# Moving the second normalisation of a token tile from ScalarE to VectorE in a conv and mixture-of-experts block

**Profiler page.** One profiled execution on the slowest core, in us unless ns is written; L12 is line 12 of the kernel. 1 busy time (PEld: TensorE's weight loads), 2 busy tenths in 40 slices (PEclk: granted clock), 3 DMA queues, 4 the chain that ended last, 5 costly groups with the idle time before them and its releaser, 6 DMA issues.

```text
span 474.0 us, 7474 instructions
## 1 busy us (share of the span) xinstructions
PE 390.9 (82%) x1939; PEld 319.0 (67%) x1940; DVE 240.4 (51%) x535; ACT 193.5 (41%) x318; POOL 202.2 (43%) x262
## 2 busy tenths in 40 slices
PE   1333339988899949899999699999999999999981
PEld 1232238767677848788887487788787887777860
DVE  4759742658434523333359625646447654664330
ACT  2568433674476223345310044515343434353110
POOL 4567273054733355348840348341624152416110
PEclk9999999999899979999999899999999999999996
DMA  8800010101111153112243316964736682643100
GB/s 281 342 1 1 0 46 22 46 0 46 45 44 46 44 183 129 66 46 90 89 157 111 112 28 253 327 242 134 257 114 229 243 278 93 229 155 116 53 22 26
DMA packets 15885, 56.23 MB, mean 119 GB/s; under 512 B 2607, under 2 KB 2607, under 8 KB 12400
## 3 DMA queue, kind: packets, MB, share of 16 engines
q1 hardware_dynamic: 10976, 40.93, 24.0%
q0 software_dynamic: 4880, 14.95, 9.4%
HBM read 43.28 MB, written 13.63 MB: 120 GB/s over the span
## 4 chain that ended last, share of the span: by engine, by line
PE 66%; DVE 9%; POOL 7%; issue 7%; ACT 4%; DMA 2%; DVEq 2%; SPq 0%; POOLq 0%; ACTq 0%
PE GU L1481 38%; PE YHX L1481 17%; PE YHX L1473 3%; PE YHX L1466 3%; PE YHX L1510 2%; DMA x_sb<-x_tok 1%; POOL w_parts L452 1%; DVEq L314 1%; DVE hidden L1070 1%; ACT scratch L658 1%; POOL roots L434 1%; DVE xT L1055 1%; POOL gates L481 1%; POOL gates L479 1%; DMA tiles<-xn_d,tokidx 1%
## 5 line engine op out<-in xcount | busy, mean ns | idle before, releaser
L1481 PE MATMUL GU<-w_parts,xT 128*128 (+1 forms) x864 | 221.3, 406 | 3.4 <-issue 2.7
L1481 PEld LDWEIGHTS GU<-w_parts,xT 128*128 128x128 f32 x864 | 161.8, 193 | 41.0 <-issue 8.9
L1481 PE MATMUL YHX<-w_parts,hT 128*128 (+1 forms) x432 | 107.8, 398 | 1.8 <-DVE hT L1064 1.7
L1481 PEld LDWEIGHTS YHX<-w_parts,hT 128*128 128x128 f32 x432 | 78.7, 188 | 17.9 <-issue 2.6
L585 POOL DMA_INDIRECT out<-x_sb,scatidx x20 | 28.8, 1439 | 103.8 <-DVE x_sb L1323 99.5
L735 ACT ACTIVATE hT<-YHX 128x512 fp32r<-128x512 f32 x36 | 21.5, 597 | 108.9 <-PE YHX L1473 108.9
L1064 DVE TENSOR_TENSOR hT<-YHX,hT 128x512 fp32r<-128x512 f32 x36 | 24.8, 689 | 76.3 <-ACT hT L735 76.2
L1070 DVE TENSOR_TENSOR hidden<-hidden,GU 128x512 f32<-128x512 f32 x36 | 24.7, 687 | 60.4 <-issue 41.2
L725 ACT ACTIVATE xT<-YHX 128x512 fp32r<-128x512 f32 x37 | 22.1, 597 | 77.1 <-PE YHX L1466 76.8
L1318 DVE TENSOR_TENSOR w_parts<-w_raw,w_parts 128x2048 f32 x19 | 43.5, 2290 | 7.2 <-ACT w_parts L825 3.8
L825 ACT ACTIVATE w_parts<-w_raw 128x2048 f32 (+1 forms) x21 | 39.5, 1913 | 0.9 <-DMA w_raw<-weights 0.8
(11 more groups left out here) (233 smaller groups left out, 446.0 us busy)
## 6 DMA issues: line engine op xcount, KB each, us to landing
w_raw<-weights SPq DMA_DIRECT2D x27, 1024.0 KB, 5.7
xn_d<-tiles SPq DMA_DIRECT2D x16, 256.0 KB, 2.0
z_d<-x_sb SPq DMA_DIRECT2D x16, 256.0 KB
x_sb<-x_tok SPq DMA_DIRECT2D x7, 512.0 KB, 12.8
x_sb<-x_tok SPq DMA_DIRECT2D x2, 256.0 KB, 2.8
tiles<-xn_d,tokidx POOLq DMA_INDIRECT x21
x_sb<-z_d,tokidx POOLq DMA_INDIRECT x20, 5.6
out<-x_sb,scatidx POOLq DMA_INDIRECT x20
```

The costliest lines, as they stand in the source:

```text
L1481: last = pe.matmul(dst, left[:, lp, kc, :], wset(q, k, wp, kc), start=(i == 0), stop=(i == 3 * KC - 1))
```

**Starting point.**

| | before |
|---|---|
| median of 3 runs | 476.07 us |
| profiled execution, its own time | 475.92 us |
| its span | 474.0 us |
| granted TensorE clock, mean | 0.977 |
| PE busy | 390.9 us (82%) |
| DVE busy | 240.4 us (51%) |
| POOL busy | 202.2 us (43%) |
| ACT busy | 193.5 us (41%) |
| L719, `norm_x` on ACT, x16 | 13.0 us, mean 812 ns |

**Computes.**

```python
x = x + conv_ref(ln_c(x))                # a gate per batch and channel times the normalised x
t = to_tokens(x)
t = t + ffn_ref(ln_t(t))                 # ln_t: (t - mean) / sqrt(var + 1e-5), over 512 channels
x = from_tokens(t)

def conv_ref(x, ...):                    # per (batch, channel): mean, max, std over 256 positions
    u = stack([mean, mx, std], -1)
    med = median(u over channels and the three statistics)      # one per batch
    z = einsum((u - med) ** 3, cfc_w) * bn_w / sqrt(1 + 1e-5) + bn_b
    return x * sigmoid(z)

def ffn_ref(x, ...):                     # 8 experts, top 1, and a shared expert
    logits = x @ router_w.T
    out = sum_e dense_w[:, e] * glu(x, w1[e], v1[e], w2[e])
    return out + glu(x, shared_gate.T, shared_up.T, shared_down.T)
```

**Patch.** For tiles 3 and up GpSimd stops after the reciprocal root and no longer computes the shift. ScalarE no longer runs `norm_x` in the loop. VectorE runs the normalisation in one instruction, subtract the mean and multiply by the root, behind `add_shared(n)` and ahead of the end-of-step piece of the search and of `keep_logits`. Tiles 0 to 2, which are normalised before the loop, stay as they were.

```diff
 def rstd_tile(t):                                   # GpSimd
     own(pool.tensor_tensor(r, x1_mv[:, u, 1:2], eps[:, 0:1], ALU.add))
+    if t >= 3:
+        pool.tensor_tensor(r, r, powers[:, 0, 0:1], ALU.pow).then_inc(rstd_b, 1)
+        return
     own(pool.tensor_tensor(r, r, powers[:, 0, 0:1], ALU.pow))
     pool.tensor_scalar(x1_shift[:, u:u + 1], x1_mv[:, u, 0:1], -1.0, r, ALU.mult, ALU.mult).then_inc(rstd_b, 1)
...
     before(n, END)                                  # ScalarE, loop
-    for t in GATED_AT.get(n, ()):
-        norm_x(t)
...
+def norm_on_dve(t):                                 # VectorE
+    u = t % RING
+    dve.wait_ge(rstd_b, t + 1)
+    dve.tensor_scalar(tiles[:, u, :], x_sb[:, t, :], x1_mv[:, u, 0:1], x1_rstd[:, u:u + 1],
+                      ALU.subtract, ALU.mult).then_inc(xn_ready, 1)
...
     add_shared(n)                                   # VectorE, loop
+    for t in GATED_AT.get(n, ()):
+        norm_on_dve(t)
     before(n, END)
```

**Estimate beforehand.** The prediction took TensorE to bound the shared expert's stage. Two exposed passes (0.7 to 1.4 us) less 0.5 us for the shift gave +0.2 to +0.9 us; it took +0.5 us: 476.5 us, range 475.2 to 477.8 us.

**After the run.** Slower: a run takes 0.69% more time than it did.

The changed kernel took 478.14 us (median of 9 runs, 476.18 to 480.32), the kernel before 475.54 us (9 runs, 472.17 to 477.07). The ratio of the means (478.37 to 475.11 us) is 1.0069, 95% interval [1.0036, 1.0101]: slower by 3.3 us, between 1.7 and 4.8. The profiled execution of the changed kernel took 478.14 us, its span is 476.2 us against 474.0 us. VectorE is busy 248.8 us (240.4 before), ScalarE 183.4 us (193.5), GpSimd 199.6 us (202.2), TensorE 392.4 us (390.9).

The account below looks back on a forecast made before the run.

Parts of the forecast that it names:

- the pass takes 0.35 to 0.69 us: VectorE's added pass: up to 0.69 us, like the same-shaped addition; about half possible, as it has no PSUM operand.
- it is exposed in step 4 by its own length: Behind the addition at 145.38 us, before the comparison releasing the count on TensorE: moved back 0.35 to 0.69 us.
- it is exposed in step 5 by its own length, and no more: Behind the addition at 156.71 us, before the diagonal releasing the spread on TensorE: moved back 0.35 to 0.69 us.
- nothing need be counted for the pass that ScalarE loses: Shared expert's steps: ScalarE loses a pass per tile, TensorE is not waiting for it, nothing counted.
- the pass is hidden in the other steps: Most steps: the added pass is hidden; in one, VectorE sits idle 3.81 us after the logits at 212.07 us.
- dropping the shift gives 0.5 us back at the gates: GpSimd's 0.26 us shift stands twice on the chain ahead of the gates, at 119.87 and 169.73 us: 0.5 us back.
- The way to the slow side that was named: VectorE reaches the pass before GpSimd has the root: a further 0.5 us in each exposed step, 478.0 us in all.
- nothing changes after this stage: After the stage of the shared expert, the change was said to alter nothing.
- The forecast of 0.5 us: Whole kernel: the net slowdown taken, +0.5 us, from a sum of +0.2 to +0.9 us.

Follow-up runs that it names:

- the second measurement: The changed kernel again with no edit, in the same rounds as the run with the pass behind in step 5 alone: 478.43 us, ratio 1.0080 to the kernel before.

**Why the prediction was wrong.**

**The main cause.** The new VectorE pass, and the earlier gating on GpSimd that the change sets free, collide in one step of the loop over token tiles, step 5, and hold TensorE up there. ScalarE, rid of its pass, normalises the next tile for the first time 3.9 us earlier against the addition of step 5 on VectorE (3.11 us ahead of it, and not 0.77 behind), so GpSimd gates that tile 2.1 us earlier (0.41 us ahead of the addition, and not 1.65 behind). VectorE, with the new pass, comes 0.46 us later to the two-element operation of the median search that releases a small matmul on TensorE (the spread). There it finds GpSimd's add 0.12 us ahead of it, and waits until that is done: 1.22 us instead of 0.22. TensorE stalls 1.79 us instead of 0.33, its granted clock falls to 0.64 in the stretch behind (1.00 before), and the gate product, the shared expert's next large product, takes 4.44 us instead of 2.83. The way from the addition of step 5 to GpSimd's first gate pass of step 6 grew from 13.28 to 15.99 us. With VectorE's pass put behind that operation in this one step, and everything else as changed, the kernel took 474.60 us against 478.43 us of the changed kernel in the same rounds, ratio 1.0000 [0.9972, 1.0027] to the kernel before, and the way took 12.98 us. The order in this single step carries the loss. The trace of the kernel before already shows the two engines colliding: the multiply of the same GpSimd gating held a 128x72 operation of VectorE for 1.09 us, which takes 0.22 us in the changed kernel. It lay behind the spread, hidden under the gate product; the change moved the collision ahead of the spread.

**Neither half does it alone.** With the pass in front but ScalarE held until it was written, the way took 13.40 us and the kernel 474.88 us (0.9976 of before). With ScalarE free but the pass behind, 13.01 us and 473.10 us (0.9920). With ScalarE held and the pass behind, 12.92 us and 474.37 us (0.9962). In the kernel before with only the early gating, 13.67 us and 476.17 us (1.0007). Of the 16.0 us, 13.40 + 13.01 - 12.92 = 13.5 us is what the two halves would give if they added up; the other 2.5 us come from their meeting.

**Step by step.**
- That the pass takes 0.35 to 0.69 us was right where it is exposed: 0.54 us, of which the chain shows 0.46. It was too small for steps 9 to 11, where GpSimd is at work beside it: 1.20 us, which is hidden.
- That it is exposed in step 4 by its own length was right: the wait of TensorE for the count, a small matmul of the search, grew from 0.18 to 0.63 us.
- That it is exposed in step 5 by its own length, and no more, is the step that failed. The delay of the spread was 1.47 us: 0.46 us the pass, 1.0 us VectorE shut out by GpSimd. Behind it the lower clock cost 1.61 us. The sum had the first term alone.
- That nothing need be counted for the pass that ScalarE loses is the root of it. TensorE did not wait for that pass, which was true; but the pass had held ScalarE back, and with it GpSimd.
- That the pass is hidden in the other steps was nearly right. In step 8, in which TensorE transposes two tiles, its second routing product waits for the logits of the first, and that wait grew from 0.36 to 0.62 us; this one was overlooked.
- That dropping the shift gives 0.5 us back at the gates was too small. It gave 0.37 us in step 3 and 0.36 us in step 6, and in step 3 the shorter wait, 1.63 us and not 2.00, had the full clock behind it: the way from the gates of step 3 to the addition of step 4 fell from 21.5 to 20.3 us, and the product behind the gates took 3.0 us in all six traces without the shift, 4.43 and 4.27 us in the two with it.
- The way to the slow side that was named, VectorE reaching the pass before GpSimd has the root, came about twice (0.37 us in step 2, 0.36 us in step 6), where nothing waited for VectorE, so it cost nothing. That its 478.0 us, which lay outside the stated range, is near the measured time is luck: the cause was another.
- That nothing changes after this stage was right: from the last gates to the end it is 269.59 us before and 269.83 after.

In the traces the loss is 0.46 + 1.47 + 1.61 + 0.26 = 3.8 us and the gain 0.37 + 1.2 + 0.36 = 1.9 us, so 1.9 us net; the spans of the two traces of the changed kernel are 2.2 and 1.9 us longer. That they agree is in part luck, as stretches outside this sum differ by up to 2.5 us from trace to trace. The measured 3.3 us (1.7 to 4.8) holds 1.9 us; the second measurement, 1.0080 [1.0052, 1.0107] or 3.8 us, does not. If the clock of the kernel before does not fall in step 3 in most of its executions, the gain is up to 1.2 us smaller and the net 3.1 us, which both hold; this was not shown. The forecast of 0.5 us had none of the large terms, on either side, and its range ended at 477.8 us, 0.3 us short of the measured 478.14.

**The clock.** In the six traces in which TensorE waited 0.33 to 0.78 us for the spread of step 5, the gate product behind took 2.8 to 2.9 us; in the two in which it waited 1.79 and 1.82 us, 4.4 us. The Trainium skill (TensorE: Matmul & The Clock Gate, section "What's actually happening") describes the low level as the default and activity as what lifts it, which agrees with these rows. There are falls that the change does not explain: the gate product behind the logits of step 8 took 4.2 to 4.4 us in four traces (the changed kernel, ScalarE held, the pass behind everywhere, and the kernel before with tile 9 early) and 2.8 to 2.9 us in the other four, with waits of 0.36 and 0.62 us in front on both sides. Such a fall makes that product 1.3 to 1.6 us longer; what brings it about was not found.

**What stays open.** With the pass behind in all steps the kernel took 0.9920 [0.9889, 0.9950] of before (6 runs), with the pass behind in step 5 alone 1.0000 [0.9972, 1.0027] (12 runs, in other rounds and on another chip). The two exposed waits between them, 0.46 us in step 4 and 0.26 us in step 8, are 0.15%, less than the distance of the intervals. What makes up the rest was not tried. Nor is it known in how many executions of the kernel before the clock falls in step 3: one trace shows it, and one of the kernel before with tile 9 early.

**What to carry to other kernels.**

Work that is taken off an idle engine is not free: ask what that engine was holding back, and where the work that now starts earlier will land. Where VectorE and GpSimd both work from SBUF, an operation of two elements can last nearly as long as the other engine's pass over a whole tile (1.22 us beside 1.32), so put what releases TensorE ahead of long passes, and the pass that nobody waits for behind it. And price a stall of TensorE with the product that follows at 1.2 GHz: here 1.0 us of being shut out cost 2.6. Look for such a collision in the trace before the change: an operation far longer than its size that ends when the other engine's does.

**What the runs showed of the hardware that was not expected.**

- VectorE's pass of 0.54 us took 1.20 us when GpSimd was in a pass over 128x512 of its own, and 1.43 us when it started just behind GpSimd's add; the two-element operation, 0.22 us, took 0.62 and 1.22 us. Where the rows show a single instruction of GpSimd (the two-element operation, and the 1.43 us), VectorE ended 0.02 to 0.3 us behind it.
- It goes the other way too: GpSimd's multiply of 1.28 us took 1.55 us in step 8 of the changed kernel, where it started 0.12 us behind VectorE's pass.
- VectorE's addition with an operand in PSUM took its usual 0.69 us in the middle of GpSimd's multiply.
- A VectorE operation on 126x6 that started 0.02 us ahead of GpSimd's add went through unhindered in 0.17 us (three traces); the two-element operation, started 0.12 us behind that add, waited for all of it.
- A wait of 1.63 us (1.61 to 1.64 in six traces) left TensorE at the full clock in step 3, behind one of 2.00 us (two traces) it fell: 0.37 us of wait were worth 1.2 us more behind it.
